# Attention and channel mixing on one core: the values of two head groups made back to back in every second step

## The chip, the cores and the metric

One core of one Trainium2 chip. The metric is the device time of one execution in microseconds, and the time before is the median of three runs.

## What is computed

The input `x` is 16 batches of 256 tokens by 128 channels, all in float32. The result is the input, normalised attention and a channel mix added together:

```python
xn = _layernorm(x, axis=-1)
qkv = jnp.einsum('bse,ehd->bshd', xn, qkv_w) + qkv_b          # 16 heads of 64
logits = jnp.einsum('bqhd,bkhd->bhqk', q, k) / jnp.sqrt(64)   # causal mask
attn = jnp.einsum('bhqk,bkhd->bqhd', softmax(logits), v)
out1 = jnp.einsum('bqhd,hde->bqe', attn, out_w) + out_b
xr, xk = mu_r * xn + (1 - mu_r) * xn_prev, mu_k * xn + (1 - mu_k) * xn_prev
out2 = sigmoid(xr @ W_r.T) * (square(relu(xk @ W_k.T)) @ W_v.T)
x + out1 + out2
```

`xn_prev` is `xn` moved on by one token.

## The kernel before

**Tiling.** The 16 heads of a batch are four groups of four heads, and a batch is four steps of the program, 0 to 3, one group each. `Step(turn, c)` names a step: `s.t` is its number in the batch, `s.back(n)` the step n earlier. Each engine has its own program, written out in order by a function `step_work(s)`; `run` calls it for eight steps ahead of the loop (four of them before batch 0), then for four steps in each of the loop's 14 turns, then for the last batch, whose end is the function `drain`. Engines wait for each other by semaphores that count up. Nothing schedules the work; the order of the calls is the order of each engine's queue.

**A group's way** takes four steps. In step s TensorE makes its scores (`score_pair`, L473, into the head banks `ps_head`, one for each head, a matmul for two heads of 64 rows each). VectorE masks them and takes the top (`top_head`, L725, "top" below), ScalarE takes the exponentials (`exp_head`, L646), VectorE inverts the sum (`invert_head`, L735), and VectorE or GpSimd normalise (`norm_head`, L742 on VectorE, L344 on GpSimd; heads 1 and 3 are GpSimd's). In step s+1 TensorE transposes the probabilities back into the same head banks (`turn_head`, L487), and VectorE (heads 0, 2, 3; L751) and ScalarE (head 1; L656) copy them out (`copy_head`) to `probsT`. The next scores need these banks, so they wait for the copies. In step s+2 TensorE makes the values' product (`pv_work`, L528, "values" below, 64 columns each, a bank `ps_attn` of its own). In step s+3 ScalarE casts it (`attn_hi`, L662), VectorE makes the rest (`split_attn`, L754, "split" below), and TensorE multiplies by the output weights (`out_work`, L406 with `ps_out`, "out-projection" below). Products of two float32 values that need their exactness are three matmuls of parts (`split_product`, L406).

**Jobs.** Between these stand the jobs of a step: the projections of queries and keys for two heads (`qk`), of values for eight heads and half the tokens (`v`), the transpose of the normalised input (`xT`), and the channel mix (`mix_rk`, `mix_v`). `JOBS` gives each step up to four of them. They alternate between two banks, `ps_side[i % 2]` for job i. TensorE makes a job when the one before it in its bank is copied out (`job_before`, `side_free`); ScalarE does the copying (`side_work`; L622 for `qk`, L628 for `v`, L633 and L634 for `xT`, L637 and L638 for `mix_rk`), and VectorE takes `mix_v` (L818).

**The order on TensorE in a step** is scores, jobs 0 and 1, the out-projection, job 2, the four transposes, job 3, values. On ScalarE: cast of the group, exp of head 0, job 0, exp 1, job 1, exp 2, job 2, copy of head 1, exp 3, job 3. On VectorE: in step 3 first `xnT_lo` (L798); then top 0, top 1, split, top 2, top 3, the batch's own work (`mix_work`: `rest` L767, `x_mix` L773, statistics L779 and L785), normalisation of head 0, the copies, the late work of a batch (`xn` L806, `y` L813, `gated` L818), normalisation of head 2.

Of the kernel before, what the change touches and what calls it, by code (L numbers as in the profile page):

```python
# [10 lines left out]
P = 128  # L11
# [11 lines left out]

STEPS = 4
# [17 lines left out]
        (("qk", 0), ("qk", 1), ("mix_v",)))  # L42
# [22 lines left out]
class Step:  # L65
# [17 lines left out]

    def count(self, per_batch, so_far):
        return self.turn * per_batch + (self.c // STEPS) * per_batch + so_far

# [20 lines left out]
    def has_job(self, i):  # L107
        return i < len(JOBS[self.t]) and self.batch(self.ahead(i))
# [5 lines left out]

    def job_before(self, i):
        if i >= 2 and self.has_job(i - 2):
            return self, i - 2
        s = self.back(1)
        return s, max(n for n in range(len(JOBS[s.t])) if n % 2 == i % 2)


def build(nc, x, xT, qkv_w, qkv_b, out_w, out_b, w_r, w_k, w_v, mu_r, mu_k, outT):
    with ExitStack() as ctx:
# [56 lines left out]
        probsT = sb("probsT", [P, 2, GROUP, CAUSAL])  # L180
        attnT_hi = sb("attnT_hi", [P, 2, PAIRS_PER * TOKENS], F32R)
        attnT_lo = sb("attnT_lo", [P, 2, PAIRS_PER * TOKENS], F32R)
# [45 lines left out]
        k_act_done = sem("k_act_done")  # L228
        k_act_split = sem("k_act_split")
# [81 lines left out]
        def _(pool):  # L311
# [36 lines left out]
            def step_work(s):  # L348
# [7 lines left out]
                if s.t == 2 and s.batch():  # L356
                    wait(pool, relu_done, s.count(1, 1))
                    pool.tensor_tensor(k_act[:], k_relu[:], k_relu[:], ALU.mult).then_inc(k_act_done, 1)
                    pool.tensor_tensor(k_act_hi[:], k_relu[:], k_relu[:], ALU.mult).then_inc(k_act_done, 1)
# [6 lines left out]
                if s.t == 0 and s.batch():  # L366
# [3 lines left out]
                    wait(pool, x_mix_hi_done, s.count(1, 1))  # L370
                    pool.tensor_tensor(x_mix_lo[:], x_mix[:], x_mix_hi[:].bitcast(F32),
                                       ALU.subtract).then_inc(x_mix_split, 1)
                if s.t == 2 and s.batch():
                    wait(pool, k_act_done, s.count(2, 2))
                    pool.tensor_tensor(k_act_lo[:], k_act[:], k_act_hi[:].bitcast(F32),
                                       ALU.subtract).then_inc(k_act_split, 1)
                if s.number() == 3:
                    for n, w in enumerate((wr_sb, wk_sb, wv_sb)):
# [3 lines left out]
                if s.number() in (-1, 0):  # L382
                    split_weights(len(CHUNKS) - 1 + s.number())
                if s.number() == 2:
                    pool.wait_ge(wo_hi_done, 1)
                    for pairs in WO_PIECES:

# [6 lines left out]
        def _(pe):  # L394
# [15 lines left out]
            def side_work(s, i):  # L410
# [3 lines left out]
                out = ps_side[i % 2]  # L414
                last, n = s.job_before(i)
                if last.has_job(n):
# [25 lines left out]
                elif kind == "mix_rk":  # L442
# [6 lines left out]
                    else:  # L449
                        wait(pe, x_mix_split, s.count(1, 1))  # L450
# [3 lines left out]
                elif kind == "mix_v":  # L454
                    if s.number() is not None and s.number() < STEPS:
                        pe.wait_ge(k_act_done, 2)
                        mm = pe.matmul(out[:, 0:TOKENS], wv_sb[:], k_act[:], start=True, stop=True)
                    else:
                        wait(pe, k_act_split, s.count(1, 1))
# [30 lines left out]
            def out_work(s):  # L490
                u = s.back(3)
                if u.batch():
# [7 lines left out]
                    for j in range(PAIRS_PER):  # L500
                        pair = PAIRS_PER * u.t + j
                        cols = slice(j * TOKENS, (j + 1) * TOKENS)
                        if j and u.number() == BATCHES * STEPS - 1:
# [3 lines left out]
                                           [a[:, u.t % 2, cols] for a in (attnT_hi, attnT_lo)],  # L507
# [394 lines left out]
```

## Time and profile before

| | |
|---|---|
| Runs, median of 3 | 508.82 us (508.71 to 510.34) |
| The profiled execution | 510.22 us |
| its span, first to last instruction | 508.4 us |
| TensorE busy, matmuls | 500.2 us, 98% |
| TensorE busy, weight loads | 430.5 us, 85% |
| ScalarE busy | 434.8 us, 86% |
| VectorE busy | 433.2 us, 85% |
| GpSimd busy | 229.1 us, 45% |
| DMA, bytes moved | 8.78 MB |
| TensorE's mean granted clock | 0.997 |

The rows further down name engines as PE (TensorE's matmuls), PEld (its weight loads), DVE (VectorE), ACT (ScalarE) and POOL (GpSimd). A timeline row gives the start in microseconds from the span's start, the duration, engine, source line, operation, output and inputs by name, how many of them were merged, and in square brackets the idle time ahead of it on its engine and what ended it. Matmuls overlap in their pipeline, so the recorded duration of one is longer than its distance to the next; a stretch of TensorE's time is read from start to start. In the loop the steps of one batch start at 248.70 (step 3 of the batch before it), 255.66 (0), 263.80 (1), 271.82 (2) and 279.32 (3) us.

### The profile page before, as it was taken

The numbers are of one execution on the slowest core, as the hardware profiler recorded it, in microseconds if no ns is written. First come the engines' busy times: TensorE is split into PE (matmuls) and PEld (weight loads), VectorE is DVE, ScalarE is ACT, GpSimd is POOL, SyncE is SP. The second block draws the span as 40 slices with busy tenths as digits, with TensorE's granted clock in tenths as the row PEclk, the third lists the DMA queues.
The fourth block names the chain that finished last, engine by engine and source line by source line (L and its number), as shares of the span: only waits on it lengthen the run. The fifth ranks groups of instructions, "written<-read, shape, count | busy, mean of one in ns | idle before, by whom it ended". The sixth has DMA issues, their size and how long they took to land.

```text
span 508.4 us, 16411 instructions
## 1 busy us (share of the span) xinstructions
PE 500.2 (98%) x4377; PEld 430.5 (85%) x4377; DVE 433.2 (85%) x2264; ACT 434.8 (86%) x1548; POOL 229.1 (45%) x417
## 2 busy tenths in 40 slices
PE   8898999999999999999999999999999999999997
PEld 7787888888888888888888888888888888888886
DVE  5787888988988988888888888989889888889877
ACT  5897989889888888889889889889889889889884
POOL 5764434444353543434444254443434444254441
PEclk9899999999999999999999999999999999999999
DMA  7000010100001010010100101000010100100000
GB/s 211 4 12 2 2 32 0 31 0 6 25 0 31 0 31 0 0 31 0 31 0 0 31 0 31 0 26 5 0 31 0 31 0 0 31 0 21 3 22 12
DMA packets 11599, 8.78 MB, mean 17 GB/s; under 512 B 1472, under 2 KB 11072, under 8 KB 11584
## 3 DMA queue, kind: packets, MB, share of 16 engines
q1 hardware_dynamic: 11008, 8.59, 5.6%
q8 instruction: 7, 0.11, 0.1%
q10 hardware_dynamic: 576, 0.01, 0.1%
q14 instruction: 8, 0.07, 0.0%
HBM read 6.50 MB, written 2.10 MB: 17 GB/s over the span
## 4 chain that ended last, share of the span: by engine, by line
PE 93%; ACT 2%; POOL 2%; issue 1%; DVE 1%; DMA 1%; SPq 0%; DVEq 0%; POOLq 0%; ACTq 0%
PE ps_side L406 31%; PE ps_head L473 18%; PE ps_attn L528 17%; PE ps_head L487 16%; PE ps_out L406 9%; ACT probs L646 1%; DMA wqkv<-qkv_w 1%; ACT qk L622 1%; PE ps_side L423 1%; POOL wo_lo L388 1%; POOL probs L344 1%; PE ps_side L528 0%; POOL mix_w_lo L380 0%; DVE scores L725 0%; ACT wo_hi L681 0%
## 5 line engine op out<-in xcount | busy, mean ns | idle before, releaser
L646 ACT ACTIVATE probs<-scores,neg_top 128x128 f32<-128x128 f32 (+1 forms) x512 | 229.5, 453 | 58.7 <-DVE neg_top L725 58.7
L344 POOL TENSOR_TENSOR probs<-probs,inv_total 128x128 f32<-128x128 f32 (+1 forms) x256 | 124.3, 506 | 234.3 <-DVE inv_total L735 234.2
L725 DVE CUSTOM_DVE_ANT_0 scores<-ps_head,mask 128x128 f32<-128x128 f32 (+1 forms) x512 | 156.9, 353 | 33.7 <-issue 33.7
L622 ACT ACTIVATE qk<-ps_side,bias 128x256 f32<-128x256 f32 x256 | 104.6, 460 | 0.6 <-PE ps_side L406 0.6
L751 DVE COPY probsT<-ps_head 128x384 f32<-128x384 f32 x191 | 97.1, 548 | 8.8 <-PE ps_head L487 5.5
L473 PE MATMUL ps_head<-qk 64*128 64x256 f32 (+1 forms) x1024 | 101.1, 337 | 0.3 <-ACT qk L622 0.3
L646 ACT ACTIVATION_READ_ACCUMULATOR probs<-scores,neg_top 128x1 f32 x512 | 99.9, 195 | 0.0
L473 PEld LDWEIGHTS ps_head<-qk 64*128 64x128 f32 x1024 | 83.2, 187 | 17.5 <-issue 11.3
L528 PE MATMUL ps_attn<-probsT,v 128*64 128x256 f32 x992 | 94.3, 332 | 1.5 <-POOL mix_w_lo L380 1.4
L487 PE MATMUL ps_head<-ident,probs 128*128 128x128 f32 x768 | 95.3, 274 | 0.0
L487 PEld LDWEIGHTS ps_head<-ident,probs 128*128 128x128 f32 x768 | 87.4, 142 | 4.5 <-issue 0.2
L528 PEld LDWEIGHTS ps_attn<-probsT,v 128*64 128x64 f32 x992 | 61.4, 136 | 32.4 <-DVE probsT L751 5.7
L742 DVE TENSOR_SCALAR probs<-probs,inv_total 128x128 f32<-128x128 f32 (+1 forms) x256 | 78.2, 348 | 2.9
L406 PE MATMUL ps_side<-xnT_hi,wq_hi 128*128 128x256 f32 x128 | 42.6, 332 | 1.7 <-issue 1.5
L725 DVE DVE_READ_ACCUMULATOR2_ANT neg_top<- 128x1 f32 x512 | 42.7, 83 | 0.0
L754 DVE TENSOR_TENSOR attnT_lo<-ps_attn,attnT_hi 128x512 fp32r<-128x512 f32 x62 | 42.6, 686 | 0.0
L735 DVE RECIPROCAL inv_total<-total 128x2 f32<-128x2 f32 x256 | 40.0, 157 | 1.0 <-ACT probs L646 0.9
L662 ACT CAST attnT_hi<-ps_attn 128x512 fp32r<-128x512 f32 x62 | 36.9, 595 | 2.8 <-PE ps_attn L528 2.7
L406 PE MATMUL ps_out<-attnT_hi,wo_hi 128*128 128x256 f32 x128 | 37.9, 296 | 0.0
L628 ACT COPY v<-ps_side 128x512 f32<-128x512 f32 x64 | 36.9, 576 | 0.0
L406 PE MATMUL ps_out<-attnT_hi,wo_lo 128*128 128x256 f32 x128 | 36.0, 282 | 0.0
L406 PE MATMUL ps_side<-xnT_lo,wk_hi 128*128 128x256 f32 x128 | 36.0, 281 | 0.0
(114 smaller groups left out, 864.7 us busy)
## 6 DMA issues: line engine op xcount, KB each, us to landing
x_in<-x SPq DMA_DIRECT2D x16, 128.0 KB, 2.1
x_res<-xT SPq DMA_DIRECT2D x16, 128.0 KB, 2.2
outT<-y SPq DMA_DIRECT2D x16, 128.0 KB, 1.8
wqkv<-qkv_w SPq DMA_DIRECT2D x4, 384.0 KB, 6.2
wo<-out_w SPq DMA_DIRECT2D x1, 512.0 KB, 8.8
mix_wr<-w_r SPq DMA_DIRECT2D x1, 64.0 KB, 7.2
mix_wk<-w_k SPq DMA_DIRECT2D x1, 64.0 KB, 6.8
mix_wv<-w_v SPq DMA_DIRECT2D x1, 64.0 KB, 7.5
```

The lines of the kernel that those rows point to most:

```text
L344: last = pool.tensor_tensor(block_probs, block_probs, inv_total[:, k, b:b + 1].to_broadcast([P, width]), ALU.mult)
L406: mm = pe.matmul(out, weights[a], acts[b], start=first and n == 0, stop=last and n == len(parts) - 1)
L473: mm = pe.matmul(ps_head[2 * j + n][:, cols], qk[at, pair, b * P:(b + 1) * P], qk[at, pair, TOKENS:TOKENS + (b + 1) * P], start=True, stop ...
L487: mm = pe.transpose(ps_head[k][:, cols], probs[:, u.t % 2, k, cols], ident[:])
L528: mm = pe.matmul(out[at, queries], v[:, b, h * D:(h + 1) * D], probsT[:, u.t % 2, 2 * j + n, cols], start=(b == 0), stop=(b == QB - 1))
L622: last = act.activation(qk[:, p, cols], out[:, cols], ACT.Identity, bias=bias[:, n, p:p + 1])
L646: last = act.activation(probs[:, s.t % 2, k, cols], scores[:, k, cols], ACT.Exp, bias=neg_top[:, k, b:b + 1], scale=-1.0, accum_out=total[ ...
L725: last = dve.tensor_tensor_reduce(scores[:, k, cols], ps_head[k][:, cols], mask[:, cols], -D ** -0.5, HIGHEST, ALU.add, ALU.min, neg_top[: ...
L735: dve.reciprocal(inv_total[:, k, :], total[:, k, :]).then_inc(inv_done, 1)
L742: last = dve.tensor_scalar(block_probs, block_probs, inv_total[:, k, b:b + 1], None, ALU.mult)
L751: dve.tensor_copy(probsT[:, u.t % 2, k, :], ps_head[k][:, 0:CAUSAL]).then_inc(probsT_dve, 1)
L754: dve.tensor_tensor(attnT_lo[:, u.t % 2, cols], out, attnT_hi[:, u.t % 2, cols].bitcast(F32), ALU.subtract).then_inc(attnT_split, 1)
```

## The change

- Values are made in the odd steps alone, two groups back to back behind job 3 (`pv_work`, `waiting`): the group three steps back in `ps_attn`, the one two steps back in a job bank (`VALUES_BANK`: bank 0 in step 1, bank 1 in step 3), once that step's last job in it is copied out.
- ScalarE's casts, VectorE's splits and the out-projections of both groups stand in the even step that follows (`made`). The first split is ahead of top 0, the second behind top 0 and a reciprocal. `probsT` has four slots instead of two, `attnT_hi` and `attnT_lo` three.
- `BANKS` gives each job its bank. The first job behind the second group in its bank (job 1 of the even steps) waits for the split of that group. `mix_v`, job 2 of step 3, becomes job 3, behind the transposes and in bank 0.
- `x_mix` moves on VectorE from step 0 to the end of step 3 of the batch before. GpSimd makes no split of `x_mix` and `k_act` in batch 0, which doesn't use them. The first casts of the mix and output weights move from ScalarE to GpSimd, and the values of batch 0's step 0 are copied out by VectorE.
- `drain` follows the same order, with three out-projections at its end.

```diff
-        (("qk", 0), ("qk", 1), ("mix_v",)))
+        (("qk", 0), ("qk", 1), None, ("mix_v",)))
+
+BANKS = ((0, 1, 0, 1), (0, 1, 0, 1), (1, 0, 1, 0), (1, 0, None, 0))
+VALUES_BANK = {1: 0, 3: 1}
...
+    def pairs_up(self):
+        return self.t % 2 == 1
+
+    def waiting(self):
+
+        return self.back(3), self.back(2)
+
+    def made(self):
+
+        return self.back(4), self.back(3)
...
     def job_before(self, i):
-        if i >= 2 and self.has_job(i - 2):
-            return self, i - 2
+
+        bank = BANKS[self.t][i]
+        here = [n for n in self.jobs_of(bank) if n < i and self.has_job(n)]
+        if here:
+            return self, here[-1], None
         s = self.back(1)
-        return s, max(n for n in range(len(JOBS[s.t])) if n % 2 == i % 2)
+        return s, s.jobs_of(bank)[-1], s.waiting()[1] if VALUES_BANK.get(s.t) == bank else None
...
-                if s.t == 0 and s.batch():
+
+                if s.t == 0 and s.batch() and not s.first_batch():
                     wait(pool, mix_done, s.count(1, 1))
...
-                out = ps_side[i % 2]
-                last, n = s.job_before(i)
-                if last.has_job(n):
+                out = ps_side[BANKS[s.t][i]]
+                last, n, values_between = s.job_before(i)
+                if values_between is not None and values_between.batch():
+                    wait(pe, attnT_split, values_between.groups())
+                elif last.has_job(n):
...
+                if second.batch():
+                    bank = VALUES_BANK[s.t]
+                    job = s.jobs_of(bank)[-1]
+                    if s.has_job(job):
+                        wait(pe, side_free[JOBS[s.t][job][0]], s.job(job))
+                    pv_group(second, ps_side[bank])
...
                 side_work(s, 0)
                 side_work(s, 1)
-                out_work(s)
+                if not s.pairs_up():
+                    for u in s.made():
+                        out_work(u)
...
             def step_work(s):
-                attn_hi(s)
+                if not s.pairs_up():
+                    first, second = s.made()
+                    attn_hi(first, ps_attn)
+                    attn_hi(second, ps_side[VALUES_BANK[s.back(1).t]])
                 exp_head(s, 0)
...
                 split_x(s)
+                if not s.pairs_up():
+                    split_attn(s.made()[0], ps_attn)
                 top_head(s, 0)
                 invert_head(u, 3)
+                if not s.pairs_up():
+                    split_attn(s.made()[1], ps_side[VALUES_BANK[u.t]])
                 top_head(s, 1)
-                split_attn(s)
                 top_head(s, 2)
```

How the rows of the written-out order read: source line, operation, output and inputs, shape, and the semaphores that it waits for.

TensorE in the loop's step 3, before, from the last matmul of job 1 on (`k_act` is the channel mix's product, `qk_ready` counts ScalarE's copies of `qk` jobs):

```order
L406 MATMUL ps_side<-xnT_hi,wk_lo 128x256
L406 MATMUL ps_out<-attnT_hi,wo_hi 128x256 [waits y_done,attnT_split]
...
L406 MATMUL ps_side<-k_act_hi,mix_w_hi 128x256 [waits k_act_split,qk_ready]
L406 MATMUL ps_side<-k_act_lo,mix_w_hi 128x256
L406 MATMUL ps_side<-k_act_hi,mix_w_lo 128x256
L257 REGISTER_ALU [waits norm_dve]
L487 MATMUL ps_head<-ident,probs 128x128 [waits masked_done]
...
L528 MATMUL ps_attn<-probsT,v 64x256 [waits v_ready,attnT_split,probsT_act,probsT_dve]
```

And with the change:

```order
L445 MATMUL ps_side<-xnT_hi,wk_lo 128x256
L286 REGISTER_ALU [waits norm_dve]
L529 MATMUL ps_head<-ident,probs 128x128 [waits masked_done]
...
L445 MATMUL ps_side<-k_act_hi,mix_w_hi 128x256 [waits k_act_split,qk_ready]
L445 MATMUL ps_side<-k_act_lo,mix_w_hi 128x256
L445 MATMUL ps_side<-k_act_hi,mix_w_lo 128x256
L569 MATMUL ps_attn<-probsT,v 64x256 [waits probsT_act,v_ready,probsT_dve,attnT_split]
...
L569 MATMUL ps_side<-probsT,v 64x256 [waits probsT_act,v_ready,probsT_dve,qk_ready]
```

The out-projection is gone, the product with `k_act` stands behind the transposes, its `qk_ready` is now that of job 1 instead of job 0, and a second group of values follows in a job bank.

TensorE in the loop's step 1, before, between jobs 1 and 2 (both `qk`):

```order
L406 MATMUL ps_side<-xnT_hi,wk_lo 128x256
L406 MATMUL ps_out<-attnT_hi,wo_hi 128x256 [waits attnT_split]
L406 MATMUL ps_out<-attnT_lo,wo_hi 128x256
L406 MATMUL ps_out<-attnT_hi,wo_lo 128x256
...
L406 MATMUL ps_side<-xnT_hi,wq_hi 128x256 [waits xnT_split,qk_ready]
```

And with the change:

```order
L445 MATMUL ps_side<-xnT_hi,wq_hi 128x256 [waits xnT_split,v_ready]
L445 MATMUL ps_side<-xnT_lo,wq_hi 128x256
L445 MATMUL ps_side<-xnT_hi,wq_lo 128x256
L445 MATMUL ps_side<-xnT_hi,wk_hi 128x256
L445 MATMUL ps_side<-xnT_lo,wk_hi 128x256
L445 MATMUL ps_side<-xnT_hi,wk_lo 128x256
L286 REGISTER_ALU
L445 MATMUL ps_side<-xnT_hi,wq_hi 128x256 [waits xnT_split,qk_ready]
```

Job 2, which waits for `qk_ready` of job 0, follows job 1 directly; the out-projection is in the even steps.

VectorE at the start of the loop's step 2 with the change (the two splits, and top 0 between them; `ISA` rows are the masking and the top):

```order
L798 TENSOR_TENSOR attnT_lo<-ps_attn,attnT_hi 128x512 [waits attnT_hi_done]
L286 REGISTER_ALU
L767 MEMSET clear 128x1 [waits exp_done,scores_done]
L769 ISA scores,neg_top<-ps_head0,mask 128x128
L769 ISA neg_top 128x1
L769 ISA scores,neg_top<-ps_head0,mask 128x256
L769 ISA neg_top 128x1
L286 REGISTER_ALU
L779 RECIPROCAL inv_total<-total 128x2 [waits norm_pool,exp_done]
L798 TENSOR_TENSOR attnT_lo<-ps_side0,attnT_hi 128x512 [waits attnT_hi_done]
```

Before, the one split stands behind the top of head 1; now one stands ahead of top 0 and the other behind it.

## Rows read from the trace of the kernel before

**Rows 1.** The page: busy time by engine, and the chain's shares by engine
```profile
PE 500.2 (98%) x4377; PEld 430.5 (85%) x4377; DVE 433.2 (85%) x2264; ACT 434.8 (86%) x1548; POOL 229.1 (45%) x417
PE 93%; ACT 2%; POOL 2%; issue 1%; DVE 1%; DMA 1%; SPq 0%; DVEq 0%; POOLq 0%; ACTq 0%
```
**Rows 2.** Windows: steps 3, 0, 1 and 2, and the loop; last columns clock, DMA
```profile
248.70:255.66 6.96, 6.96 (x68) 6.12 (x66) 6.32 (x35) 6.13 (x24) 2.51 (x5) 1.00 0.19 57
255.66:263.80 8.14, 8.14 (x70) 6.79 (x68) 7.17 (x36) 6.95 (x26) 2.94 (x5) 1.00 0.00 0
263.80:271.82 8.02, 8.02 (x77) 7.22 (x75) 7.01 (x41) 6.99 (x26) 4.32 (x7) 1.00 0.00 0
271.82:279.32 7.50, 7.50 (x66) 6.26 (x64) 6.16 (x33) 6.73 (x26) 3.78 (x7) 1.00 0.00 0
41.36:469.97 428.61, 428.61 (x3797) 369.32 (x3795) 372.98 (x1974) 375.17 (x1344) 189.64 (x336) 1.00 0.04 13
```
**Rows 3.** Timeline of ScalarE, steps 3 and 1
```profile
252.85 0.82 ACT L622 ACTIVATE qk<-ps_side,bias 128x256 f32<-128x256 f32 x2
...
265.53 0.40 ACT L646 ACTIVATE probs<-scores,neg_top 128x128 f32<-128x128 f32 x1 [1.03 <-DVE neg_top L725]
...
266.43 0.81 ACT L622 ACTIVATE qk<-ps_side,bias 128x256 f32<-128x256 f32 x2
```
**Rows 4.** Timeline of TensorE's matmuls, steps 3, 0, 1 and 2
```profile
251.74 0.28 PE L406 MATMUL ps_out<-attnT_hi,wo_hi 128*128 128x256 f32 x1
...
252.45 0.28 PE L406 MATMUL ps_side<-k_act_hi,mix_w_hi 128*128 128x256 f32 x1
...
258.74 0.38 PE L406 MATMUL ps_out<-attnT_hi,wo_hi 128*128 128x256 f32 x1
...
262.35 1.52 PE L528 MATMUL ps_attn<-probsT,v 128*64 128x256 f32 x16
...
266.84 0.28 PE L406 MATMUL ps_out<-attnT_hi,wo_hi 128*128 128x256 f32 x1
...
276.25 1.47 PE L487 MATMUL ps_head<-ident,probs 128*128 128x128 f32 x12
277.56 0.38 PE L423 MATMUL ps_side<-ident,xn 128*128 128x128 f32 x2
```
**Rows 5.** Timeline of TensorE's matmuls, the last group of values
```profile
502.56 0.87 PE L528 MATMUL ps_side<-probsT,v 128*64 128x256 f32 x8
503.26 0.82 PE L528 MATMUL ps_head<-probsT,v 128*64 128x256 f32 x8
```
**Rows 6.** Timeline of VectorE, steps 0, 2 and the start of 3
```profile
258.00 0.69 DVE L754 TENSOR_TENSOR attnT_lo<-ps_attn,attnT_hi 128x512 fp32r<-128x512 f32 x1
...
273.44 0.28 DVE L725 CUSTOM_DVE_ANT_0 scores<-ps_head,mask 128x128 f32<-128x128 f32 x1
...
274.00 0.69 DVE L754 TENSOR_TENSOR attnT_lo<-ps_attn,attnT_hi 128x512 fp32r<-128x512 f32 x1
...
276.78 1.68 DVE L751 COPY probsT<-ps_head 128x384 f32<-128x384 f32 x3 [0.23 <-PE ps_head L487]
...
278.83 0.54 DVE L742 TENSOR_SCALAR probs<-probs,inv_total 128x128 f32<-128x128 f32 x2
279.71 0.43 DVE L798 TENSOR_TENSOR xnT_lo<-xnT,xnT_hi 128x256 fp32r<-128x256 f32 x1 [0.34 <-ACT xnT_hi L634]
280.30 0.29 DVE L725 CUSTOM_DVE_ANT_0 scores<-ps_head,mask 128x128 f32<-128x128 f32 x1 [0.17 <-issue]
```
**Rows 7.** Waits in the loop: us in total, times, longest us
```profile
PEld ps_out L406 <- DVE attnT_lo L754: 2.4, 14, 0.2
```
**Rows 8.** Timeline of TensorE's matmuls ahead of the loop
```profile
20.41 0.36 PE L406 MATMUL ps_side<-xnT_hi,wq_hi 128*128 128x256 f32 x1 [1.53 <-issue]
...
39.91 1.52 PE L528 MATMUL ps_attn<-probsT,v 128*64 128x256 f32 x16 [1.43 <-POOL mix_w_lo L380]
```
**Rows 9.** Windows, 22 to 24 us; the clock is the third figure from the end
```profile
22.00:24.00 2.00, 2.00 (x10) 2.00 (x9) 1.19 (x3) 1.63 (x6) 1.77 (x4) 0.50 0.00 0
```

More of the change, by code:

```diff
@@ L107, in has_job @@
     def has_job(self, i):
-        return i < len(JOBS[self.t]) and self.batch(self.ahead(i))
+        return JOBS[self.t][i] is not None and self.batch(self.ahead(i))
+    def pairs_up(self):
[4 more added lines that the diff above has]
+        return self.back(4), self.back(3)
     def job(self, i):
@@ L528, in pv_pair, with pv_group, pv_work @@
                         mm = pe.matmul(out[at, queries], v[:, b, h * D:(h + 1) * D],
-                                       probsT[:, u.t % 2, 2 * j + n, cols], start=(b == 0), stop=(b == QB - 1))
+                                       probsT[:, u.t, 2 * j + n, cols], start=(b == 0), stop=(b == QB - 1))
                 return mm
-            def pv_work(s, out=ps_attn):
-                u = s.back(2)
-                if u.batch():
-                    for k in (DVE_HEADS[-1], ACT_HEADS[-1]):
-                        wait(pe, copied(k), u.copies(k))
-                    wait(pe, v_ready, u.values())
-                    wait(pe, attnT_split, u.back(1).groups())
-                    for j in range(PAIRS_PER):
-                        mm = pv_pair(u, j, out, j * TOKENS)
-                    mm.then_inc(pv_done, 1)
+            def pv_group(u, out):
+                for k in (DVE_HEADS[-1], ACT_HEADS[-1]):
+                    wait(pe, copied(k), u.copies(k))
+                wait(pe, v_ready, u.values())
+                for j in range(PAIRS_PER):
+                    mm = pv_pair(u, j, out, j * TOKENS)
+                mm.then_inc(pv_done, 1)
+            def pv_work(s):
+                if not s.pairs_up():
+                    return
+                first, second = s.waiting()
+                if first.batch():
+                    wait(pe, attnT_split, first.back(1).groups())
+                    pv_group(first, ps_attn)
+                if second.batch():
[4 more added lines that the diff above has]
+                    pv_group(second, ps_side[bank])
             def step_work(s):
@@ L616, in side_work @@
                 kind, *what = JOBS[s.t][i]
-                out = ps_side[i % 2]
-                wait(act, side_done[kind], s.job(i)) if kind != "mix_v" else None
+                out = ps_side[BANKS[s.t][i]]
+                if kind != "mix_v" and not (kind == "v" and s.number() == 0):
+                    wait(act, side_done[kind], s.job(i))
                 if kind == "qk":
@@ L623, in side_work @@
                     last.then_inc(qk_ready, 1)
-                elif kind == "v":
+                elif kind == "v" and s.number() != 0:
                     half, b = what[0] // QB, what[0] % QB
@@ L768, in mix_work, with mixed_input @@
                                              op0=ALU.mult, op1=ALU.add).then_inc(residue_done, 1)
-                if s.t == 0 and s.batch():
-                    wait(dve, step_done, s.count(1, 1))
-                    wait(dve, side_done["mix_rk"], s.count(1, 0))
+            def mixed_input(s):
+                if s.t == 3 and s.batch(1):
+                    wait(dve, step_done, s.count(1, 2))
+                    wait(dve, side_done["mix_rk"], s.count(1, 1))
                     for n in range(2):
```

155 lines of the change are left out of this document (82 added, 73 removed).

## The prediction

> **What bounds the kernel now.** I read the page's busy shares first, then its chain, then the windows of the four steps of one batch, then the timelines of ScalarE, TensorE and VectorE inside them. TensorE is busy 98% of the span, and 93% of the chain that ended last is its own [rows 1]. In the loop it never idles: busy 428.61 us of 428.61, at the full granted clock (the higher of its two levels) [rows 2]. That is 14 passes of 30.61 us. A pass is a step 3, 0, 1 and 2 of 6.96, 8.14, 8.02 and 7.50 us [rows 2]. VectorE and ScalarE are busy 6.1 to 7.2 us of each step [rows 2]: spare time, but only 0.6 to 1.4 us of it. So a microsecond that TensorE waits is a microsecond more, unless it is saved elsewhere. Below, S is the start of a step's scores, which is the left edge of its window [rows 2].
>
> A chain of fixed length runs inside each step: scores, top (VectorE), exp (ScalarE), copy of a job (ScalarE). It starts with the scores, whatever TensorE does next. In step 1 ScalarE idles 1.03 us, starts the first exp at 265.53, S+1.73, and copies job 0 (a `qk`) from 266.43 to 267.24, S+3.44 [rows 3]. In step 3 the copy of job 1 runs from 252.85 to 253.67, S+4.97 [rows 3]. Between first exp and that copy ScalarE has only the exps and job copies of these heads to do, without a pause, so nothing in its queue can be taken away to bring them forward.
>
> **The work that moves.** Values of a group take 1.45 us from their first matmul to the next step's scores (262.35 to 263.80) [rows 2, 4]. They leave the even steps and stand twice in the odd ones. The out-projection of a group takes 0.71 us (251.74 to 252.45) [rows 4]. It leaves the odd steps and stands twice in the even ones. The second group of values has no change of the array's shape ahead of it. In the tail, half a group takes 0.70 us when more of its kind follow (502.56 to 503.26), its own entry included [rows 5]. So the second group is at most 1.45 and near twice 0.70 less the entries in it. With an entry put at 0.05 (an estimate, the difference of 0.75 and 0.70) it is 1.30, which I take; with 0.10 it is 1.20, the lower end. A pass then saves twice 0.15. The Trainium skill, TensorEngine Tiling (Array Packing), Key Properties, says that a change of tiling mode, not of the tile, drains TensorE; by that rule alone the pass gains these 0.30 us, 4 us over the loop, and the trace's 0.70 for a half beside the 0.75 that is left of 1.45 agrees in direction.
>
> **The waits that it adds.** When TensorE has to wait ahead of a job, I add 0.10 for weights that could not be loaded ahead: the first matmul at 258.74, behind such a wait, is 0.38 us where its like at 251.74 is 0.28 [rows 4]. From the end of the split at 258.69 [rows 6] to that matmul it is 0.05.
>
> Step 1. Job 2 goes to the bank of job 0, free at S+3.44. Today the out-projection starts ahead of it at 266.84, S+3.04 [rows 4], and lasts 0.71, so job 2 comes at S+3.75 and waits for nothing. Without it TensorE is there at S+3.04 and can start at S+3.49: 0.45 + 0.10 = 0.55. Step: 8.02 - 0.71 + 0.55 + 1.30 = 9.16, **+1.14**.
>
> Steps 0 and 2. Job 1 goes to the bank that holds the second group of values, and waits for VectorE's second split, which stands one top ahead of where the split is today. In step 2 that place is 273.44 instead of 274.00, S+1.62 [rows 6]; a split is 0.69 [rows 6], so the bank is free at S+2.36 with the 0.05. TensorE comes to job 1 0.71 ahead of S+3.04, at S+2.33: 0.03 + 0.10 = 0.13. In step 0 the split is at 258.00 [rows 6], so its new place is S+1.78, and the same sum gives 0.30; there today's wait ahead of the out-projection, 0.05 and the 0.10 for weights, goes (14 times in the loop, for this split [rows 7]). ScalarE's cast of the second group can start when the scores do, and is no bound. Step 0: 8.14 - 1.45 + 0.71 - 0.15 + 0.30 = 7.55, **-0.59**. Step 2: 7.50 - 1.45 + 0.71 + 0.13 = 6.89, **-0.61**.
>
> What values hid in the even steps is VectorE's and ScalarE's copying out of the head banks, which the next scores need. In step 2 the transposes move from 276.25, S+4.43, to S+5.27. The copies end 2.21 us after that (278.46) [rows 4, 6], at S+7.48; the scores that need the last of them start 0.75 into step 3, at S+7.64: just hidden, and 0.1 to 0.3 if a copy is later. But VectorE is late behind them. Its last normalisation ends at 279.37 [rows 6], 3.12 us after the transposes' start, so now at S+8.39, and step 3 begins at S+6.89. First `xnT_lo` (0.43, from 279.71 [rows 6]; VectorE's records overlap by nearly 0.1), then top 0: step 3's S+1.83, where it is S+0.98 today (280.30 less 279.32) [rows 6].
>
> Step 3. The product with `k_act` moves behind the transposes, to bank 0, which job 1 now uses. That copy ends at S+4.97 at best [rows 3], and with VectorE 0.85 late at S+5.82 to 5.86. TensorE leaves the transposes at S+4.35 (3.04, and 1.31 from 276.25 to 277.56 [rows 4]), or 0.5 later if it waits for `xnT_lo` ahead of job 0, which the wait for the bank swallows. So the product starts at S+5.91; with its 0.35 (three matmuls, half of the out-projection's six), 0.10 for weights and 0.10 for the change of shape, values start at 6.46, and the step is 6.46 + 1.45 + 1.30 = 9.22, **+2.26**. With VectorE in time it is 5.02 and 8.33, +1.37. Behind this one product stand both groups of values and the whole next step.
>
> Other moves. `x_mix` leaves VectorE's step 0 for the end of step 3, where VectorE ends near S+8.4 of 9.2: hidden, and if that room went it would delay the first split, which has a microsecond more. No DMA moves.
>
> A pass: -0.59 + 1.14 - 0.61 + 2.26 = **+2.20**, times 14 = **+30.8 us**.
>
> The start. GpSimd no longer splits `x_mix` in batch 0, so it splits the last weights sooner. Most of the idle 1.53 us before 20.41 [rows 8] goes, and with it the half clock (granted 0.50, the lower level, from 22 to 24 us [rows 9]), some 1.7 us over the six around it. The 1.43 us wait for `mix_w_lo` at 39.91 [rows 8] goes, and one out-projection moves past the loop's entry. Against that stand step 1's 0.55, step 3's wait, and a step 2 that the copies limit. Bounds 0 and -5; I take **-3.0**, nearer to the two idle times that surely go. The end: one group of values more behind the last regular step, **+1.3** (0 to 2). Span: 508.4 + 30.8 - 3.0 + 1.3 = 537.5. The profiled execution took 510.22, 1.8 above its span and 1.4 above the runs' median of 508.82. So against the median: **538 us**.
>
> **Rivals.** (a) VectorE is in time for step 3. For it: it is busy only 6.16 of step 2's 7.50 [rows 2]. Against: that spare time lies ahead of the scores, not behind the transposes. Step 3 is then +1.37, a pass +1.31, in all 525 us. (b) The other side: the waits for bank 0 in steps 1 and 3 vanish. It decides whether ScalarE has copied job 0 by S+3.04 and job 1 by S+4.35, so the first exp would have to come 0.4 to 0.6 us sooner after the scores than it does. Then a pass is -0.89 + 0.59 - 0.74 + 0.59 = -0.45, the loop -6.3, the start up to -4.7, the end +1.3: 499 us. For it speaks only that an odd step no longer begins with ScalarE's cast; against it, that ScalarE idles behind that cast already [rows 3]. (c) The clock. Behind the idle 1.53 us the granted clock fell, behind the 1.43 us it did not [rows 8, 9]. If step 3's new wait made it fall in every pass, 14 times 1.7 us is 24 more: 562 us. The Trainium skill, TensorE: Matmul & The Clock Gate, A second HAM failure mode, tells of a kernel whose TensorE pauses at PSUM banks in each round and whose clock goes up and down with it; one of the trace's two cases agrees. (d) That it doesn't do what it says: the written-out order shows both moves, so this has no chance of its own.
>
> **Numbers.** Forecast, with VectorE late: 0.60; (a) 0.25; (b) 0.09; (c) 0.04; savings and waits that cancel 0.02. The likeliest case with its bounds is 533 to 544. Reaching over (a) with the same bounds, the range is **519 to 546**; (b), (c) and the cancelling are left out. About 0.3%, 1.5 us, can be told from no change. Faster 0.09, same 0.02, slower 0.89.
>
> **What would show it.** Right: steps 0 to 3 of some 7.5, 9.2, 6.9 and 9.2 us; in step 1 a gap of 0.4 ahead of the third job and in step 3 one of over a microsecond ahead of the product with `k_act`, both released by ScalarE's `qk`; top 0 of step 3 at S+1.8; TensorE's share under 95%. Wrong in size: that top near S+1.0 and a step 3 of 8.3. Wrong in kind: TensorE without gaps in the loop, or gaps at the scores, which I call hidden.

## The result

The changed kernel takes 543.8 us (median; 543.5 to 544.1), the kernel before 509.6 us in the same comparison (508.7 to 510.3): a ratio of 1.067, 95% interval 1.065 to 1.069. It is slower by 34 us, as forecast in kind. The forecast was 538.0 us, in a range of 519 to 546. The kernel before has two levels: of 38 runs of it beside the experiments, 15 had a mean granted clock of 0.997 and took 510.0 to 510.5 us, 23 had 1.000 and took 508.4 to 509.1, and its profiled execution is of the first kind.

### The profile page after: what moved, and what is told of

The parts are those of the page before. It is cut to its first block, busy times and chain, and to the rows that moved or that the text cites. A ratio compares the mean times of both kernels' runs of the same rounds, so it can differ in the third digit from the quotient of the medians.

```text
span 542.3 us, 16190 instructions
## 1 busy us (share of the span) xinstructions
PE 507.3 (94%) x4377; PEld 435.2 (80%) x4377; DVE 443.2 (82%) x2266; ACT 435.7 (80%) x1542; POOL 226.0 (42%) x420
## 4 chain that ended last, share of the span: by engine, by line
PE 56%; ACT 17%; DVE 12%; issue 12%; DVEq 1%; ACTq 1%; DMA 1%; POOL 0%; SPq 0%
PE ps_side L445 19%; ACT probs L692 10%; PE ps_attn L569 8%; PE ps_head L529 8%; PE ps_side L569 7%; PE ps_head L515 7%; ACT qk L668 5%; PE ps_out L445 5%; DVE probsT L795 3%; DVE scores L769 3%; DVE neg_top L769 1%; DVE xnT_lo L850 1%; DVE y L865 1%; DVE probs L786 1%; DVEq L286 1%
## 5 line engine op out<-in xcount | busy, mean ns | idle before, releaser
L769 DVE CUSTOM_DVE_ANT_0 scores<-ps_head,mask 128x128 f32<-128x128 f32 (+1 forms) x512 | 152.7, 352 | 9.2 <-issue 9.2
L795 DVE COPY probsT<-ps_head 128x384 f32<-128x384 f32 x191 | 98.9, 551 | 33.3 <-PE ps_head L529 28.5
L786 DVE TENSOR_SCALAR probs<-probs,inv_total 128x128 f32<-128x128 f32 (+1 forms) x256 | 81.6, 361 | 2.9
L445 PE MATMUL ps_side<-xnT_hi,wq_hi 128*128 128x256 f32 x128 | 45.4, 355 | 16.9 <-ACT qk L668 10.2
L445 PEld LDWEIGHTS ps_side<-xnT_hi,wq_hi 128*128 128x128 f32 x128 | 23.9, 187 | 31.4 <-ACT qk L668 13.3
L569 PE MATMUL ps_attn<-probsT,v 128*64 128x256 f32 (+1 forms) x512 | 48.7, 332 | 0.1
L569 PE MATMUL ps_side<-probsT,v 128*64 128x256 f32 x504 | 46.4, 326 | 0.0
L569 PEld LDWEIGHTS ps_attn<-probsT,v 128*64 128x64 f32 x512 | 31.7, 136 | 13.9 <-DVE probsT L795 0.6
L798 DVE TENSOR_TENSOR attnT_lo<-ps_attn,attnT_hi 128x512 fp32r<-128x512 f32 x32 | 22.1, 691 | 23.5 <-ACT attnT_hi L707 21.8
L569 PEld LDWEIGHTS ps_side<-probsT,v 128*64 128x64 f32 x504 | 33.0, 137 | 9.3 <-issue 0.2
```

The source lines that it names most:

```text
L445: mm = pe.matmul(out, weights[a], acts[b], start=first and n == 0, stop=last and n == len(parts) - 1)
L569: mm = pe.matmul(out[at, queries], v[:, b, h * D:(h + 1) * D], probsT[:, u.t, 2 * j + n, cols], start=(b == 0), stop=(b == QB - 1))
L769: last = dve.tensor_tensor_reduce(scores[:, k, cols], ps_head[k][:, cols], mask[:, cols], -D ** -0.5, HIGHEST, ALU.add, ALU.min, neg_top[: ...
L786: last = dve.tensor_scalar(block_probs, block_probs, inv_total[:, k, b:b + 1], None, ALU.mult)
L795: dve.tensor_copy(probsT[:, u.t, k, :], ps_head[k][:, 0:CAUSAL]).then_inc(probsT_dve, 1)
L798: dve.tensor_tensor(attnT_lo[:, u.slot(), cols], out, attnT_hi[:, u.slot(), cols].bitcast(F32), ALU.subtract).then_inc(attnT_split, 1)
```

## The profile after

The page of the profiled execution (544.1 us, a span of 542.3), busy time by engine and the chain's shares, against [rows 1]:

```profile
PE 507.3 (94%) x4377; PEld 435.2 (80%) x4377; DVE 443.2 (82%) x2266; ACT 435.7 (80%) x1542; POOL 226.0 (42%) x420
PE 56%; ACT 17%; DVE 12%; issue 12%; DVEq 1%; ACTq 1%; DMA 1%; POOL 0%; SPq 0%
```

TensorE has almost the same work (7 us more busy) and a share of 94%, not 98%. Its share of the chain that ended last fell from 93% to 56%; ScalarE and VectorE now stand in it with 17% and 12%. Both are busy 80 and 82% of the span: no engine is full, and the time is set by waits from one to another.

The windows, against [rows 2]: one pass (steps 2, 3, 0 and 1), then the loop and the two microseconds in which the clock had been low before [rows 9]. The columns are length, busy TensorE, weight load, VectorE, ScalarE, GpSimd, granted clock, DMA share, GB/s.

```profile
254.61:261.50 6.89, 6.89 (x56) 6.13 (x54) 5.14 (x29) 5.76 (x20) 3.77 (x7) 1.00 0.00 0
261.50:270.59 9.09, 7.84 (x76) 6.47 (x75) 8.66 (x42) 7.15 (x28) 2.51 (x5) 1.00 0.14 43
270.59:278.14 7.55, 7.53 (x61) 6.53 (x59) 5.68 (x31) 6.24 (x22) 3.15 (x6) 1.00 0.00 0
278.14:287.66 9.52, 8.86 (x85) 7.56 (x84) 7.81 (x43) 7.90 (x29) 3.99 (x7) 1.00 0.00 0
...
39.24:501.96 462.72, 436.05 (x3796) 373.91 (x3794) 382.40 (x1975) 378.72 (x1344) 187.99 (x336) 1.00 0.04 12
...
22.00:24.00 2.00, 1.67 (x13) 1.25 (x13) 2.00 (x7) 2.00 (x10) 1.85 (x5) 1.00 0.00 0
```

A pass is 33.05 us, where it was 30.61. TensorE idles 1.25 us in step 3 and 0.66 in step 1, and the clock is at its higher level all through. The loop is 34.1 us longer (462.72 less 428.61), begins 2.1 us sooner (39.24, not 41.36), and what comes behind it takes 1.9 us more (542.3 less 501.96, against 508.4 less 469.97).

TensorE's timeline, against [rows 4], shows the waits and the pair of values:

```profile
263.48 0.36 PE L445 MATMUL ps_side<-xnT_hi,wq_hi 128*128 128x256 f32 x1 [0.40 <-DVE xnT_lo L850]
264.97 1.47 PE L529 MATMUL ps_head<-ident,probs 128*128 128x128 f32 x12
267.29 0.39 PE L445 MATMUL ps_side<-k_act_hi,mix_w_hi 128*128 128x256 f32 x1 [0.85 <-ACT qk L668]
...
267.84 1.52 PE L569 MATMUL ps_attn<-probsT,v 128*64 128x256 f32 x16
...
270.59 1.58 PE L515 MATMUL ps_head<-qk 64*128 64x256 f32 x16
...
281.99 0.39 PE L445 MATMUL ps_side<-xnT_hi,wq_hi 128*128 128x256 f32 x1 [0.66 <-ACT qk L668]
```

In step 3 (S = 261.50) the first job waits 0.40 us for `xnT_lo`, the product with `k_act` 0.85 us for ScalarE's copy of the second job. From 267.84 to the next scores at 270.59 the two groups of values take 2.75 us. In step 1 (S = 278.14) the third job waits 0.66 us for ScalarE's copy of the first. Over the execution, the same waits (us in total, times, longest us), against the single line of [rows 7]:

```profile
PE ps_side L445 <- ACT qk L668: 22.2, 31, 0.8
PE ps_side L445 <- DVE xnT_lo L850: 6.1, 15, 0.5
```

The waits behind `qk` are 31, two to a pass and three outside. One step is longer than forecast, step 1: 9.52, not 9.16. Its top 0 on VectorE starts at 279.48, S+1.34, where I had carried over S+0.98. The rows of VectorE and GpSimd ahead of it, and then those of the same place in the kernel before:

```profile
278.16 0.15 DVE L779 RECIPROCAL inv_total<-total 128x2 f32<-128x2 f32 x1
278.35 1.20 DVE L786 TENSOR_SCALAR probs<-probs,inv_total 128x128 f32<-128x128 f32 x2
279.48 0.28 DVE L769 CUSTOM_DVE_ANT_0 scores<-ps_head,mask 128x128 f32<-128x128 f32 x1
...
277.93 1.27 POOL L402 TENSOR_TENSOR x_mix_lo<-x_mix,x_mix_hi 128x512 fp32r<-128x512 f32 x1
```

```profile
263.17 0.90 DVE L742 TENSOR_SCALAR probs<-probs,inv_total 128x128 f32<-128x128 f32 x2
264.78 0.28 DVE L725 CUSTOM_DVE_ANT_0 scores<-ps_head,mask 128x128 f32<-128x128 f32 x1 [0.71 <-issue]
...
262.68 1.04 POOL L368 TENSOR_TENSOR x_mix_hi<-x_mix,ones 128x512 fp32r<-128x512 f32 x1
```

The last normalisation of step 0 takes 1.20 us instead of 0.54 [rows 6]. It ends 0.35 us behind the end of GpSimd's `x_mix_lo` (279.55 and 279.20). Before, it met `x_mix_hi`, took 0.90, and again ended 0.35 us behind it (264.07 and 263.72). The stretch was in the trace before, but there VectorE stood idle for 0.71 us behind it, until top 0 could start at 264.78 (S+0.98), so it cost nothing. What changed is the time of the two operations: with `x_mix` gone from VectorE's step 0, GpSimd comes to `x_mix_lo` 0.80 us sooner (S+7.34, not S+8.14), while VectorE's last normalisation starts 0.25 us later (S+7.76, not S+7.51).

## The experiments

Each one starts from the changed kernel. The steps named are S to S of one pass in the loop, in the order 3, 0, 1, 2; the changed kernel has 9.09, 7.55, 9.52 and 6.89.

### One edit at a time

**The product with `k_act` in a place of its own**

```diff
                 out = ps_side[BANKS[s.t][i]]
                 last, n, values_between = s.job_before(i)
-                if values_between is not None and values_between.batch():
+                if kind == "mix_v" and s.number() != BATCHES * STEPS - 1:
+                    out = ps_out[:, TOKENS:]
+                    wait(pe, gated_done, s.count(1, 0))
+                    wait(pe, y_done, s.count(1, 0))
...
+                elif values_between is not None and values_between.batch():
```

> The product with k_act of step 3 goes into the unused half of the out-projection's bank, at the same place behind the transposes, so it no longer waits for ScalarE's copy of the second job. Theory: the wait of 1.0 us for the bank in step 3 is what makes that step long (forecast 2.26 of the pass's 2.20). The product starts at S+4.8 instead of S+5.79, step 3 falls from 9.09 to about 8.0 us, a pass by 1.1, in all 15 us: 527 to 531 us. Rival: VectorE, which is late behind step 2's values anyway, is the bound: the wait comes back at the splits of step 0 or at the scores, and less than half of it is gained: 537 to 544 us.

527.4 us, 16.4 less than the changed kernel (ratio to the kernel before 1.036, 1.034 to 1.038). TensorE goes from the transposes into the product without a gap, and on into the values (in the last batch the product stays in its old bank):

```profile
257.26 1.47 PE L537 MATMUL ps_head<-ident,probs 128*128 128x128 f32 x12
258.49 0.36 PE L447 MATMUL ps_out<-k_act_hi,mix_w_hi 128*128 128x256 f32 x1
...
259.01 1.52 PE L579 MATMUL ps_attn<-probsT,v 128*64 128x256 f32 x16
```

The product starts at S+4.71 (S = 253.78), not S+5.79. Steps: 7.99, 7.55, 9.53, 6.89; only step 3 moved, by 1.10, 15.4 us over 14 passes. The wait for the bank was the largest term, as forecast, and nothing took its place in this version.

**The out-projection of group 1 back in step 1**

```diff
-                if not s.pairs_up():
-                    for u in s.made():
-                        out_work(u)
+                if s.t == 0:
+                    out_work(s.made()[0])
+                if s.t == 1:
+                    out_work(s.back(1).made()[1])
+                if s.t == 2:
+                    for u in s.made():
+                        out_work(u)
```

> The out-projection of group 1 stands in step 1 ahead of the third job, as before the change, instead of in step 0; everything else is as in the changed kernel. Theory: in step 1 TensorE waits 0.66 to 0.9 us for ScalarE's copy of the first job because the 0.71 us of out-projection that covered it are gone; back in its place, it covers all but 0.1 to 0.2. Step 0 loses 0.71 but its second job then comes 0.71 sooner to the bank with the second group of values, whose split it must wait for: 0 to 0.3 given back there. Net 0.4 to 0.7 a pass: 534 to 538 us. Rival: the cost is the order of the split alone and the step 0 wait swallows all of the 0.7: 542 to 545 us.

533.3 us, 10.5 less (1.048, 1.046 to 1.050). Steps: 9.09, 7.07, 9.32, 6.89. Step 1 has all of the work that it had before and the second group of values (8.02 + 1.30 = 9.32), and no wait left. Step 0 gave up 0.71 us of work and became only 0.48 shorter, and a new wait shows most of the reason:

```profile
272.29 1.58 PE L515 MATMUL ps_head<-qk 64*128 64x256 f32 x16 [0.17 <-DVE probsT L799]
```

The scores of step 1 wait for copies out of the head banks. Nothing is left behind the transposes of step 0 to cover them but one job.

**The transposes of step 1 ahead of the third job**

```diff
+                if s.t == 1:
+                    for k in range(GROUP):
+                        turn_head(s, k)
                 side_work(s, 2)
                 v_bias_work(s, 1)
-                for k in range(GROUP):
-                    turn_head(s, k)
+                if s.t != 1:
+                    for k in range(GROUP):
+                        turn_head(s, k)
```

> In step 1 the transposes of the probabilities stand ahead of the third job, so that 1.3 us of work lies in front of the job that waits for ScalarE's copy of the first. Theory: the third job no longer waits, but the fourth (the mixed product) then follows the third with nothing between and waits for ScalarE's copy of the second job, which ends near S+4.3 to 4.7: 0.3 to 0.5 us a pass is gained, 536 to 540 us. Rival: the transposes then wait for the copies or normalisations of the step before (they come 1.3 us sooner), and as much is lost as gained or more: 543 to 552 us.

537.2 us, 6.6 less (1.056, 1.053 to 1.058). Steps: 9.08, 7.55, 9.11, 6.89. The third job waits for nothing; the fourth, the mixed product, waits 0.24 us for ScalarE's copy of the second job. The transposes did not wait for anything new. Cover is what this wait wants, and whose work gives it does not matter.

**GpSimd's `x_mix` split sooner**

The two splits go ahead of GpSimd's own normalisation of head 1 in step 0:

```diff
+                if s.t == 0 and s.batch() and not s.first_batch():
+                    wait(pool, mix_done, s.count(1, 1))
...
                 norm_head(s, 1)
-                if s.t == 0 and s.batch() and not s.first_batch():
-                    wait(pool, mix_done, s.count(1, 1))
...
```

> GpSimd splits x_mix (x_mix_hi, x_mix_lo) ahead of its own normalisation in step 0, not behind it. Theory: step 1 of the changed kernel took 9.52 us instead of my 9.16 because VectorE's last normalisation of step 0 ran beside GpSimd's x_mix_lo and took 1.20 us instead of 0.55, so that top 0 of step 1 ended at S+1.34 and not S+0.98, and the third job started at S+3.85 and not S+3.49. Apart, the normalisation is back under 0.7 us, top 0 near S+1.0, step 1 9.1 to 9.2, a pass 0.36 us shorter, 5 us in all: 538 to 540 us. Rival: GpSimd's work beside it is no cause, the normalisation stays near 1.2 us whatever GpSimd does and the time stays at 543.8 within 1.5 us. Rival: GpSimd's normalisation of head 1, now later, makes its transposes late: slower, 544 to 550 us.

538.4 us, 5.4 less (1.058, 1.056 to 1.060). Steps: 9.09, 7.55, 9.18, 6.89. The last normalisation of step 0 is 0.55 us again, and the third job of step 1 starts at S+3.49, the place of my forecast. The rows of VectorE and GpSimd show where the collision went:

```profile
271.66 1.51 DVE L809 SCALAR_TENSOR_TENSOR rest<-gated,x_res 128x256 f32<-128x256 f32 x1
273.10 0.15 DVE L778 RECIPROCAL inv_total<-total 128x2 f32<-128x2 f32 x1
...
275.40 0.55 DVE L785 TENSOR_SCALAR probs<-probs,inv_total 128x128 f32<-128x128 f32 x2
...
271.60 1.30 POOL L400 TENSOR_TENSOR x_mix_lo<-x_mix,x_mix_hi 128x512 fp32r<-128x512 f32 x1
```

`rest`, which takes 0.42 us elsewhere, now meets `x_mix_lo` and takes 1.51. In the middle of step 0 nobody waits for that; at its end somebody did.

### The edits together

**Three edits.** The first two and the last of those above.

> The product with k_act in its own half bank, group 1's out-projection in step 1 and x_mix split early on GpSimd, together. Theory: the waits are separate and the gains add, but for the x_mix split, which has nothing left to gain once the out-projection covers step 1's wait. Steps 3, 0, 1, 2 of 7.99, 7.07, 9.32 and 6.89 us, a pass of 31.27, against 33.05; in all 16.4 + 10.5 us less than the changed kernel: 517 us, range 515 to 520. Rival: a shorter step 3 makes VectorE, which is already without a pause in step 0, later there, and the first gap is at the scores of step 1 (0.17 us with group 1 in step 1 alone): 520 to 526 us.

518.4 us (1.017, 1.016 to 1.019). Steps: 7.97, 7.08, 9.41, 6.89, a pass of 31.35. The gains nearly add: 25.4 us less than the changed kernel, against 26.9 for the two single ones; step 1 is 9.41 instead of 9.32. The rival's gap is there, 0.16 to 0.18 us at the scores of step 1, but it isn't longer than in the version with the out-projection alone. It now ends with ScalarE's copy of `probsT`, and no longer with VectorE's.

**VectorE's row reordered.** On top of the three edits.

```diff
                 u = s.back(1)
-                split_x(s)
...
                 top_head(s, 3)
-                mix_work(s)
+                if s.t == 3:
+                    make_y(s)
                 statistics(s)
...
                 invert_head(s, 2)
+                mix_work(s)
                 late_work(s)
+                if s.t == 2:
+                    split_x(s.back(-1))
                 norm_head(s, 2)
```

On ScalarE the copy of the transposed x goes ahead of the last exp of step 2.

> As three_edits, and xnT_lo is made in step 2 ahead of VectorE's last normalisation (ScalarE copies the transposed x ahead of its last exp), y in step 3 behind the tops, rest in step 0 behind the copies. Theory: what is left of step 3's excess is VectorE's lateness: the wait of 0.40 us for xnT_lo (and the 0.10 for weights behind it) goes, and step 0's 0.17 at the scores goes: a pass of 31.27 less 0.67 is 30.6, the same as before the change; 508 to 511 us. Rival: ScalarE's copy of the transposed x waits ahead of the last exp and delays GpSimd's normalisation of head 3 and with it the transposes: 512 to 518 us.

514.5 us (1.010, 1.008 to 1.011): in the rival's range, and a miss for the theory. Steps: 7.78, 7.07, 9.32, 6.88. The wait for `xnT_lo` is gone, but step 3 is only 0.19 shorter, because from the start of its transposes to the values there are now 1.99 us and not 1.75, with a gap inside the transposes. Whether that gap is the rival's is taken up in the last experiment. Step 0 did not move at all; the scores behind it wait 0.15 to 0.16 us for VectorE's copy of `probsT`. In both versions VectorE loses time to `x_mix_lo` ahead of its copies: in the three edits `rest` met it (1.50 us instead of 0.42), here the first normalisation (1.37 instead of 0.55).

**The out-projection ahead of the second job, in even steps.** Otherwise as the last.

```diff
+                if s.t in (0, 2):
+                    out_work(s.made()[0])
                 side_work(s, 1)
-                if s.t == 0:
-                    out_work(s.made()[0])
...
+                if s.t in (1, 2):
+                    out_work(s.back(s.t % 2).made()[1])
```

> As vector_reordered, and in the even steps the first out-projection stands ahead of the second job, so that it covers the wait for VectorE's second split (forecast as 0.30 us in step 0 and 0.13 in step 2). Theory: a pass falls by up to 0.4 us to 30.2, below the 30.61 before the change, of which the pairing of the values explains 0.30: 503 to 506 us. Rival: in the even steps VectorE's row of tops, normalisations and copies, not the bank, sets when the next scores can start, and nothing is gained: 508 to 511 us.

512.5 us (1.0055, 1.004 to 1.007), above both ranges, which stood on the 508 to 511 us that the last version had missed. Steps: 7.77, 7.08, 9.31, 6.76. In step 2 the 0.13 us that I had forecast for the second split is gained (6.89 to 6.76). In step 0 TensorE is ahead by more, but waits 0.42 to 0.44 us at the scores instead of 0.16: 7.08 us is a floor that other engines set. Of the two waits read, one ended with VectorE's copy and the other with ScalarE's: that two rows were equally late could be seen here. The rival's claim holds for step 0 and the theory for step 2.

### What sets the floor of step 0

In that version VectorE's first normalisation of step 0 took 1.38 us, again beside `x_mix_lo`:

```profile
258.79 1.38 DVE L799 TENSOR_SCALAR probs<-probs,inv_total 128x128 f32<-128x128 f32 x2
...
258.53 1.29 POOL L402 TENSOR_TENSOR x_mix_lo<-x_mix,x_mix_hi 128x512 fp32r<-128x512 f32 x1
```

So the split went to the head of GpSimd's step 0, where VectorE reads PSUM:

```diff
             def step_work(s):
+                if s.t == 0 and s.batch() and not s.first_batch():
+                    wait(pool, mix_done, s.count(1, 1))
...
                 norm_head(s.back(1), 3)
```

> As all_reordered, but GpSimd's two splits of x_mix stand at the very head of its step 0, where VectorE runs tops and no normalisation. In all_reordered the first normalisation of step 0 ran beside x_mix_lo and took 1.38 us where it takes 0.55 elsewhere, and the next scores waited 0.44 us for copies that stand behind it. Theory: normalisations of VectorE are slow beside a GpSimd operation on SBUF, wherever the two meet. Apart, it is 0.55 again, step 0 falls from 7.08 to 6.5 to 6.7 us, a pass to 30.4 to 30.5, in all 505 to 507 us. Rival: tops or the splits on VectorE are slowed by GpSimd just as much, so the collision only moves: 511 to 514 us.

512.6 us (1.0065, 1.005 to 1.008): no gain. The normalisation is back at 0.55 and VectorE's copies end at 261.13 (259.45 and 1.68), 0.4 us sooner in their step (S+6.68, not S+7.09). The scores still wait. TensorE's row, then ScalarE's, then the new meeting of VectorE and GpSimd:

```profile
261.53 1.58 PE L522 MATMUL ps_head<-qk 64*128 64x256 f32 x16 [0.43 <-ACT probsT L712]
...
260.43 0.58 ACT L684 COPY v<-ps_side 128x512 f32<-128x512 f32 x1
260.89 0.49 ACT L712 COPY probsT<-ps_head 128x384 f32<-128x384 f32 x1
...
256.23 0.67 DVE L811 TENSOR_TENSOR attnT_lo<-ps_side,attnT_hi 128x512 fp32r<-128x512 f32 x1
...
256.13 1.30 POOL L385 TENSOR_TENSOR x_mix_lo<-x_mix,x_mix_hi 128x512 fp32r<-128x512 f32 x1
```

The theory was right on the normalisation and wrong on the step. The time lies in the rival's range, but not by the rival's cause: tops and splits of VectorE are not slowed (0.42 and 0.67 to 0.69 us, as elsewhere). There was a second row just as late. ScalarE runs from its first exp (256.35, S+1.90) to the end of the `probsT` copy (261.38) without a pause.

**ScalarE's head copied first.** Otherwise as the last.

```diff
                 exp_head(s, 2)
-                side_work(s, 2)
+                if s.t != 0:
+                    side_work(s, 2)
                 copy_head(s, 1)
+                if s.t == 0:
+                    side_work(s, 2)
```

> As x_mix_first, and in step 0 ScalarE copies its head's transposed probabilities (probsT) ahead of the third job's values copy, not behind it. In x_mix_first GpSimd no longer stretched the normalisation, VectorE's copies ended 0.5 us sooner, and the time did not move: the scores of step 1 still waited 0.44 us, now for ScalarE's probsT, and step 0 stayed at 7.08 us. Theory: ScalarE's row from its first exp (S+1.90) to that copy (S+6.9), without a pause, is the bound of step 0 since the values no longer lie behind the transposes; 0.46 us of it is the values copy. Behind this edit the wait goes, step 0 takes 6.6 to 6.7 us, 0.43 a pass, 6 us in all: 506 to 508 us, under the kernel before. Rival: VectorE's copy, which ends only 0.3 us ahead of ScalarE's, sets it then and 0.1 to 0.2 a pass is gained: 509 to 511 us. Rival: the delayed values copy holds up step 1's first job in the same bank: 512 us or more.

505.3 us, ratio 0.993 (0.992 to 0.995): faster than the kernel before, by 3 us. Steps 1, 2, 3 and 0 by the windows:

```profile
227.82:237.13 9.31, 9.31 (x91) 8.25 (x90) 7.66 (x44) 8.87 (x32) 2.93 (x6) 1.00 0.00 0
237.13:243.90 6.77, 6.77 (x57) 6.07 (x55) 5.01 (x29) 5.41 (x18) 3.78 (x7) 1.00 0.00 0
243.90:251.67 7.77, 7.77 (x76) 6.44 (x76) 7.61 (x41) 7.03 (x28) 2.52 (x5) 1.00 0.17 51
251.67:258.27 6.60, 6.60 (x55) 5.80 (x53) 6.35 (x33) 5.58 (x20) 4.24 (x6) 1.00 0.00 0
```

Step 0 fell by 0.48, the wait at the scores is gone, and a pass is 30.45 us, 0.16 under the 30.61 before the change, 2.2 us over the loop. The pairing saves 0.30 a pass, and the 0.15 ahead of step 0's out-projection has gone as well. Of these 0.45, 0.22 are given back in step 3 (7.77, where 6.96 - 0.71 + 1.30 is 7.55) and 0.06 in step 0 (6.60, where 8.14 - 1.45 - 0.15 is 6.54).

**The reciprocal first in step 3** was to remove those 0.22 us, and is a miss. It was run on `x_mix_first`.

```diff
+                if s.t == 3:
+                    invert_head(u, 3)
                 top_head(s, 0)
-                invert_head(u, 3)
+                if s.t != 3:
+                    invert_head(u, 3)
```

> As x_mix_first, and in step 3 VectorE makes the reciprocal of step 2's last head ahead of its first top, so that GpSimd normalises that head some 0.5 us sooner. Theory: in step 3 of all_reordered the transposes take 1.48 us from start to the next product instead of 1.23, because the last head's normalisation on GpSimd ends late; that 0.25 us goes: 3 us less than x_mix_first, 501 to 504 us, below the kernel before (508.5 to 510). Rival: the top comes 0.09 us later in each step 3 and the transposes' bubble has another cause: within 1.5 us of x_mix_first.

517.7 us (1.017, 1.015 to 1.019), 5 us slower than without it, where neither the theory nor the rival had put it. GpSimd's normalisation did start sooner (S+1.91, not S+2.39), and yet the transposes of step 3 took longer:

```profile
252.20 1.90 PE L536 MATMUL ps_head<-ident,probs 128*128 128x128 f32 x12
```

They had taken 1.57. In VectorE's queue the reciprocal waits for ScalarE's last exp, and all four tops stand behind it: the last one ends 0.33 us later than before (S+4.33, not S+4.00), which is what the transposes lost. They write the head banks that the tops read. So it is VectorE's tops that stretch the transposes, and not GpSimd. In `x_mix_first` the tops end no later than before the change (S+4.00 and S+3.99); but TensorE now comes to the transposes at S+3.04, where an out-projection and the product with `k_act` had held it until S+4.10. This too is cover that was moved away.

## Why the prediction was right, and where it was off

**What bounds the kernel, and the work that moves.** Held. A pair of values takes 2.75 us where two single ones took 2.90, the sum of 1.45 and 1.30 that was forecast.

**Steps 0 and 2.** 7.55 and 6.89, as forecast to 0.01 us. What went unsaid is how near step 0 was to its floor of 7.07 to 7.08. I called the copies of step 2 "just hidden"; they were, and no scores waited. With half a microsecond less of TensorE's work, it was step 0's copies that were no longer hidden, as the experiments with one out-projection less in step 0 show. The values had been their cover.

**Step 3.** 9.09, forecast 9.22. The chain was right in each link: VectorE late by 0.8 (top 0 at S+1.75, forecast S+1.83), `xnT_lo` late and swallowed, the product at S+5.79 (forecast S+5.91). With the bank wait taken away, step 3 falls to 7.99: its price is 1.10 us.

**Step 1.** This is the term that was mis-sized: +1.50, forecast +1.14. The mechanism was the one that I named, and two kinds of cover each removed the wait ahead of the third job. But I took the time of top 0 from a step in which VectorE had been in time, and of the moved `x_mix` said only that it was hidden. Its splits on GpSimd, which came 0.80 us sooner with it, stretched VectorE's normalisation by 0.65 us (1.20 against 0.55); taking them away from there gave 0.34 us a pass back, nearly all of the 0.36. The trace before had shown the same stretch, 0.35 us, in a place where it cost nothing.

**Start and end.** The start gave 2.1 us, forecast 3.0. The idle 1.53 us became 0.55 and the clock stayed at its higher level, but four waits of 0.33 to 0.84 us for ScalarE and VectorE took their place ahead of the loop. The end cost 1.9 us, forecast 1.3.

**The sum.** The loop is 3.3 us over the forecast (34.1 and 30.8), the start 0.9, the end 0.6, and 1.1 come from the profiled execution, which stood 1.4 us over the runs' median before and 0.3 after. Together that is 5.9 us, against 5.8 between 538.0 and 543.8. The last term is a gain that the forecast counted twice. The profiled execution is one with the low clock at the start. The start's -3.0 has that clock's 1.7 us among its gains, and then 1.4 us more were taken off to come to a median of 508.82 us, which is at the level of the runs without it.

**The rivals.** (a) fell: VectorE was not in time. (b) fell in the kernel as changed; its place was right, though: without the waits for bank 0 and those behind them, and with one out-projection back in step 1, the paired values come to 505.3 us, 6 us above the 499 of that rival. (c) fell: 14 passes with waits of 0.85 and 0.66 us, and a granted clock of 1.00 throughout.

## What to carry to other kernels

Work that is moved to save a change of the array's shape leaves the place that it covered; look for what ran beside it on the other engines, and for the copy or bank that the next instruction needs. Here a move meant to save 4 us made the kernel 34 us slower, and the largest part, 16 us, came from one small product put behind a late copy. When a wait is removed and the time doesn't move, a second row was as late as the first: look at who releases the same instruction now, before the next edit. And a duration carried from one step to another holds only if what runs beside it on the other engines is the same.

## What was not expected of the hardware

Some of VectorE's operations that read and write SBUF alone were held while GpSimd ran a long operation on SBUF, and those that read PSUM were not. A normalisation took 0.90, 1.20 and 1.38 us instead of 0.55 in three kernels, `rest` 1.51 instead of 0.42. Each ended 0.27 to 0.35 us behind the end of GpSimd's operation, so it looks held to that end and not slowed. By the Trainium skill, SBUF — State Buffer, SBUF: two separate sides, VectorE and GpSimd share a pair of ports as "an exclusive lock, not a bandwidth split": it is taken by a VectorE operation in a 2-port mode or with two inputs in SBUF, or by one of GpSimd, and the one that comes second is blocked for the whole instruction of the other. These four rows agree with it: `rest` has two inputs in SBUF; that the normalisations, with one, run in a 2-port mode is not shown by any run here. The tops and the splits of the values, which read a PSUM bank, took their usual 0.42 and 0.67 to 0.69 us beside the same GpSimd operations. So did the small reciprocals, though they read and write SBUF alone: 0.15 us at 278.16 in the changed kernel, while `x_mix_lo` ran (277.93 to 279.20).

The clock fell in the profiled execution of the kernel before behind one idle stretch of 1.53 us [rows 8, 9]. It did not fall in each execution of that kernel: the mean granted clock was 0.997, as in the profiled one, in 15 of 38, and 1.000 in 23. So the idle stretch alone may not decide it; only one execution has a trace, and the cause stays open. In the changed kernel, with idle stretches of at most 0.85 us in each pass, it stayed at the higher level from 22 us to the end of the loop.
